# Pooled maps by algebra, a reordered convolution stage, and the last maps of pairs 6 to 15 in expert slots 1, 3, 4, 5 and 6

### What is the reference?

```python
def reference(x, ...):                      # x: (32, 64, 16, 16) float32
    x = x + _L0_conv_ref(_gn(x), ...)       # one gate: max and mean over H, 5x5 convolution, sigmoid
    x = x + _L1_conv_ref(_gn(x), ...)       # three gates b1, b2, b3, mixed by a softmax
    t = _to_tokens(x)                       # 32 x 256 tokens of 64
    t = t + _L2_attn_ref(_ln_t(t), ...)     # gated mean over a window of 16
    t = t + _L2_ffn_ref(_ln_t(t), ...)      # 8 experts, top 2, 64 -> 256 -> 64, gelu
    t = t + _L3_attn_ref(_ln_t(t), ...)     # causal softmax average over blocks
    t = t + _L3_ffn_ref(_ln_t(t), ...)
    return _from_tokens(t, x)

def _gn(v, G=32):                           # mean and variance over 2 channels x 16 x 16
    ...
def _L0_conv_ref(x, W, b):                  # x0 = x with axes 1 and 2 swapped
    z = stack([max(x0, axis=1), mean(x0, axis=1)])
    return x * sigmoid(conv(z, W) + b)
def _L1_conv_ref(x, ...):
    b1 = _gate(x.transpose(0, 2, 1, 3), w_cw)   # z = [max, mean] over H, 7x7 convolution, batch norm, sigmoid
    b2 = _gate(x.transpose(0, 3, 2, 1), w_hc)   # the same over W
    b3 = _gate(x, w_hw)                         # the same over C
    pooled = ((b1 + b2 + b3) / 3).mean(axis=(2, 3))
    wts = softmax(conv1d(pooled, w1d), axis=1)
    return (wts * stack([b1, b2, b3])).sum(axis=1)
```

### What was edited?

- The column means of the second cw pooling are no longer summed from X by TensorE; they, and the maxima, are worked out from those of the first gate: (z * g01 - g0m - mean) * rstd.
- The hc maximum is taken from X and normalised with its mean, instead of from xn; all column means for hc come from TensorE, none from GpSimd.
- VectorE updates all four groups of X; GpSimd none.
- Two of the first stage's column maxima come behind the statistics, and the group sums are split around the means.
- TensorE runs the cw convolution ahead of the first turns, and the hc convolution ahead of the other turns. The first pooled product is taken early.
- GpSimd subtracts the low halves of the weights in four pieces, after zhc.
- The last maps of pairs 6 to 15 are made in slots 1, 3, 4, 5, 6 (before: 0, 1, 2, 3, 4) and turned in 2, 4, 5, 6, 7 (before: 1 to 5).

The tables that number the semaphore counts are left out.

```diff
@@ -365,9 +360,9 @@
...
-        MAPS_AT = (("A", -2), ("B", -2), ("B", -1), ("A", 0), ("B", 0), ("A", 1), ("B", 1), ("A", 2))
-        TURN_AT = (("A", -2), ("A", -1), ("A", 0), ("B", 0), ("A", 1), ("B", 1), ("A", 2), ("B", 2))
-        TURNED = {0: 0, 2: 1, 4: 2, 6: 3, 7: 7}
+        MAPS_AT = (("A", -2), ("B", -2), ("B", -1), ("B", 0), ("B", 1), ("A", 2), ("B", 2), ("A", 3))
+        TURN_AT = (("A", -2), ("A", -1), ("A", 0), ("A", 1), ("A", 2), ("B", 2), ("A", 3), ("B", 3))
+        TURNED = {0: 0, 2: 1, 4: 2, 6: 3}
@@ -446,27 +441,14 @@
...
-            last = (slice(None), slice(BP - XG, BP), slice(None))
-            lastX = X[last].rearrange("p b (h w) -> p b h w", w=W)
-            pool.wait_ge(conv_v, CONV_V["g01"])
-            own.did(pool.tensor_tensor(lastX, lastX, bc(g01[last].unsqueeze(2), [P, XG, H, W]), ALU.mult))
-            pool.wait_ge(conv_p, CONV_P[f"xa_{NG - 1}"])
-            own.did(pool.tensor_tensor(lastX, lastX, bc(g0m[last].unsqueeze(2), [P, XG, H, W]), ALU.subtract))
-
-            first, rest = slice(0, W1_COL[1]), slice(W1_COL[1], WS_COLS)
             pool.wait_ge(conv_v, CONV_V["var1"])
...
-            half = X[:, BP // 2:, :].rearrange("p b (h w) -> p b h w", w=W)
-            n = W // 2
+            pool.wait_ge(weights_in, 16 * 7)
             pool.wait_ge(high_done, 3)
-            while n:
-                own.did(pool.tensor_tensor(colsum[n], half[:, :, :, 0:n], half[:, :, :, n:2 * n], ALU.add))
-                pool.wait_ge(conv_p, CONV_P[f"cols_{n}"])
-                half, n = colsum[n], n // 2
-
-            pool.wait_ge(weights_in, 16 * 7)
-            for cols in (first, rest):
+            pool.wait_ge(conv_v, CONV_V["zhc"])
+            for q in range(4):
+                cols = slice(q * (WS_COLS // 4), (q + 1) * (WS_COLS // 4))
                 pool.tensor_tensor(wsl[:, cols], wsf[:, cols], wsh[:, cols], ALU.subtract).then_inc(low_done, 1)
@@ -580,18 +562,17 @@
...
-            for g in range(NG):
-                channel_means(g)
-
...
                                    bias=bn[:, 0, 1:2], scale=bn[:, 0, 0:1]))
-            for g in range(NG, 2 * NG):
+            for g in range(NG):
                 channel_means(g)
...
                                    bias=bn[:, 1, 1:2], scale=bn[:, 1, 0:1]))
+            for g in range(NG, 2 * NG):
+                channel_means(g)
             act.wait_ge(conv_t, CONV_T["yhw"])
@@ -726,26 +707,29 @@
...
-            def row_means(bank, half):
+            def row_means(bank, half, rows=range(H)):
                 b = slice(half * HB, (half + 1) * HB)
-                for h in range(H):
+                for h in rows:
                     m = pe.matmul(ps[:, bank, half * HB * W:(half + 1) * HB * W], avg, X[:, b, h * W:(h + 1) * W],
...
-            def column_means(bank, half):
+            def column_means(bank, half, cols=range(W)):
                 b = slice(half * HB, (half + 1) * HB)
-                for w in range(W):
+                for w in cols:
                     m = pe.matmul(ps[:, bank, half * HB * H:(half + 1) * HB * H], avg,
...
-            def group_sums(tag, last):
+            def group_means(last):
...
+
+            def group_squares(tag):
+
@@ -762,20 +746,22 @@
...
             row_means(0, 0)
-            group_sums("0", f"st0_{BP - 1}")
             for g in range(NG // 2, NG):
                 pe.wait_ge(x_in[g], 16)
-            own.did(row_means(0, 1))
+            group_means(f"st0_{BP - 1}")
+            row_means(0, 1, range(H // 2))
+            group_squares("0")
+            own.did(row_means(0, 1, range(H // 2, H)))
             pe.wait_ge(bands_in[0], 32)
...
             pe.wait_ge(conv_v, CONV_V[f"x1_{NG // 2 - 1}"])
-            row_means(4, 0)
-            pe.wait_ge(conv_p, CONV_P[f"x1_{NG - 1}"])
-            group_sums("1", f"st1_{BP - 1}")
-            own.did(row_means(4, 1))
-            own.did(column_means(7, 0))
+            column_means(7, 0)
+            group_means(f"st1_{BP - 1}")
+            column_means(7, 1, range(W // 4))
+            group_squares("1")
+            own.did(column_means(7, 1, range(W // 4, W)))
@@ -793,16 +779,15 @@
...
-            for g in range(NG):
-                turn_maps(g)
-
...
             own.did(conv(ps[:, 5, 0:BP * W], VCW, zcw, K1, W))
-            for g in range(NG, 2 * NG):
+            for g in range(NG):
                 turn_maps(g)
...
             own.did(conv(ps[:, 7, 0:BP * W], VHC, zhc, K1, H))
+            for g in range(NG, 2 * NG):
+                turn_maps(g)
             pe.wait_ge(mhw_in, 16 * H)
@@ -843,7 +828,7 @@
...
             pe.wait_ge(high_done, 3)
-            pe.wait_ge(low_done, 2)
+            pe.wait_ge(low_done, 4)
@@ -1017,12 +1002,16 @@
...
+            def column_max(g):
+                own.did(dve.tensor_reduce(zmax[:, g * XG:(g + 1) * XG, :],
+                                          X[:, g * XG:(g + 1) * XG, :].rearrange("p b (h w) -> p b w h", w=W), AX.X, ALU.max))
+
...
                     own.did(dve.bn_stats(st[:, bp, :], X[:, bp, :]))
-                own.did(dve.tensor_reduce(zmax[:, g * XG:(g + 1) * XG, :],
-                                          X[:, g * XG:(g + 1) * XG, :].rearrange("p b (h w) -> p b w h", w=W), AX.X, ALU.max))
+                if g < NG // 2:
+                    column_max(g)
             dve.wait_ge(sc_in, 16)
@@ -1030,7 +1019,7 @@
...
-            def group_norm(tag):
+            def group_norm(tag, meanwhile):
@@ -1040,10 +1029,13 @@
...
                 own.did(dve.scalar_tensor_tensor(dev[:], dev[:], float(HW // 2), st[:, :, 2:6:3], ALU.mult, ALU.add))
+                meanwhile()
                 dve.wait_ge(conv_t, CONV_T["gv" + tag])
...
-            group_norm("0")
+            group_norm("0", lambda: column_max(2))
+            column_max(3)
+            v("zmax0_3")
@@ -1066,16 +1058,21 @@
...
             for g in range(NG):
-                if g < NG - 1:
-                    own.did(dve.tensor_tensor(part(X, g), part(X, g), over_rows(g01, g), ALU.mult))
-                    v(f"xa_{g}")
-                    own.did(dve.tensor_tensor(part(X, g), part(X, g), over_rows(g0m, g), ALU.subtract))
-                    v(f"x1_{g}")
-                else:
-                    dve.wait_ge(conv_p, CONV_P[f"x1_{g}"])
+                own.did(dve.tensor_tensor(part(X, g), part(X, g), over_rows(g01, g), ALU.mult))
+                v(f"xa_{g}")
+                own.did(dve.tensor_tensor(part(X, g), part(X, g), over_rows(g0m, g), ALU.subtract))
+                v(f"x1_{g}")
                 for bp in range(g * XG, (g + 1) * XG):
                     own.did(dve.bn_stats(st[:, bp, :], X[:, bp, :]))
-            group_norm("1")
+            own.did(dve.tensor_tensor(tmpw[:, 0], zmax[:], g01[:], ALU.mult))
+            own.did(dve.tensor_tensor(tmpw[:, 1], ps[:, 0, 0:BP * W].rearrange("p (b w) -> p b w", b=BP), g01[:], ALU.mult))
+
+            def gate_means():
+                v("cwg1")
+                own.did(dve.tensor_tensor(tmpw[:], tmpw[:], bc(g0m[:].unsqueeze(1), [P, 2, BP, W]), ALU.subtract))
+
+            group_norm("1", gate_means)
+            own.did(dve.tensor_reduce(zmax[:], X[:].rearrange("p b (h w) -> p b h w", w=W), AX.X, ALU.max))
@@ -1086,21 +1083,23 @@
...
-            own.did(dve.tensor_reduce(zmax[:], X[:].rearrange("p b (h w) -> p b w h", w=W), AX.X, ALU.max))
-
+            mb2, rb2 = (bc(a[:].unsqueeze(1).unsqueeze(3), [P, 2, BP, W]) for a in (mean, rstd))
+            own.did(dve.tensor_tensor(tmpw[:], tmpw[:], mb2, ALU.subtract))
             dve.wait_ge(conv_p, CONV_P["rstd1"])
             own.did(dve.scalar_tensor_tensor(shift[:], mean[:], -1.0, rstd[:], ALU.mult, ALU.mult))
+            v("zcm")
+            own.did(dve.tensor_tensor(zcw[:, :, :, K1 // 2:K1 // 2 + W], tmpw[:], rb2, ALU.mult))
             for bp in range(BP // 2):
...
-            v("cwmax")
+            v("hcmax")
+            v("zcw")
             own.did(dve.tensor_tensor(tmpw[:, 0], zmax[:], mb, ALU.subtract))
-            dve.wait_ge(conv_t, CONV_T["hsum1"])
-            own.did(dve.tensor_tensor(tmpw[:, 1], ps[:, 4, 0:BP * W].rearrange("p (b w) -> p b w", b=BP), mb, ALU.subtract))
-            v("zcm")
-            own.did(dve.tensor_tensor(zcw[:, 0, :, K1 // 2:K1 // 2 + W], tmpw[:, 0], rb, ALU.mult))
-            own.did(dve.tensor_tensor(zcw[:, 1, :, K1 // 2:K1 // 2 + W], tmpw[:, 1], rb, ALU.mult))
+            dve.wait_ge(conv_t, CONV_T["wsum1"])
+            own.did(dve.tensor_tensor(tmpw[:, 1], ps[:, 7, 0:BP * H].rearrange("p (b h) -> p b h", b=BP), mb, ALU.subtract))
+            v("zhm")
+            own.did(dve.tensor_tensor(zhc[:, :, :, K1 // 2:K1 // 2 + H], tmpw[:], rb2, ALU.mult))
@@ -1112,31 +1111,24 @@
...
-            dve.wait_ge(conv_s, CONV_S[f"xn_{BP - 1}"])
-            own.did(dve.tensor_reduce(zhc[:, 0, :, K1 // 2:K1 // 2 + H], xn[:].rearrange("p b (h w) -> p b h w", w=W),
-                                      AX.X, ALU.max))
```

(46 more changed lines are left out.)

### What does the profiler show before the change?

The page is one execution under the profiler, slowest core; times in us unless marked ns, Lnnn a source line. Parts: engine busy times, 40 slices in busy tenths (PEclk is TensorE's granted clock), DMA queues, the critical chain, the costliest instruction groups (busy, mean ns, idle before and its releaser), DMA issues.

```text
span 790.3 us, 13649 instructions
## 1 busy us (share of the span) xinstructions
PE 703.3 (89%) x3266; PEld 423.1 (54%) x3266; DVE 597.4 (76%) x2212; ACT 528.1 (67%) x1107; POOL 277.4 (35%) x420
## 2 busy tenths in 40 slices
PE   3577823699989999999999999999999999999996
PEld 3476622455545555555555555555555555555553
DVE  6489577788888878787878787878787878887532
ACT  0032101487767888787888888888888888888873
POOL 4435001233323434343334343433333333433321
PEclk9868955599999999999999999999999999999998
DMA  8900000000000000000000000000000000000000
GB/s 196 228 8 1 1 0 1 0 2 1 1 1 1 2 0 8 2 8 0 7 0 7 0 7 0 7 7 0 7 0 7 0 7 1 8 1 7 8 7 14
DMA packets 10248, 11.06 MB, mean 14 GB/s; under 512 B 6304, under 2 KB 8992, under 8 KB 10016
## 3 DMA queue, kind: packets, MB, share of 16 engines
q1 hardware_dynamic: 9840, 9.63, 5.1%
q10 hardware_dynamic: 368, 0.97, 0.5%
HBM read 8.50 MB, written 2.10 MB: 13 GB/s over the span
## 4 chain that ended last, share of the span: by engine, by line
PE 52%; DVE 23%; ACT 10%; issue 10%; POOL 2%; DMA 1%; ACTq 0%; DVEq 0%; POOLq 0%
PE ps L888 19%; PE ps L850 10%; PE ps L851 8%; ACT bands L659 4%; ACT wsf L621 2%; DVE ts_l L1289 2%; PE ps L757 2%; PE ps L879 2%; PE ps L944 2%; PE ps L908 2%; ACT rT L693 1%; ACT ts_l L651 1%; DVE xn L1094 1%; DVE nst_B L1247 1%; PE ps L969 1%
## 5 line engine op out<-in xcount | busy, mean ns | idle before, releaser
L621 ACT ACTIVATE wsf<-ps,b1s 128x512 f32<-128x512 f32 x512 | 331.0, 689 | 94.6 <-PE ps L851 92.6
L888 PE MATMUL ps<-wsf,w 128*64 128x512 f32 x1024 | 248.0, 605 | 1.4 <-DVE bands L1226 1.0
L1226 DVE SCALAR_TENSOR_TENSOR bands<-ps,b2s,bands 128x512 f32<-128x512 f32 x128 | 95.8, 749 | 51.8 <-PE ps L888 48.6
L480 POOL TENSOR_TENSOR gxn<-gxn,bands 128x512 f32<-128x512 f32 x64 | 82.0, 1282 | 121.6 <-DVE T L1491 65.3
L888 PEld LDWEIGHTS ps<-wsf,w 128*64 128x64 f32 x1024 | 62.8, 136 | 99.5 <-issue 83.4
L850 PE MATMUL ps<-ts_pa,wsx 128*128 128x512 f32 x256 | 108.7, 425 | 0.0
L850 PE MATMUL ps<-ts_pb,wsx 128*128 128x512 f32 x256 | 106.9, 417 | 0.0
L851 PE MATMUL ps<-ts_pa,wsx 128*128 128x512 f32 x256 | 102.2, 399 | 0.0
L851 PE MATMUL ps<-ts_pb,wsx 128*128 128x512 f32 x256 | 101.0, 394 | 0.0
L506 POOL TENSOR_TENSOR bands<-bands 128x32 f32<-128x32 f32 x32 | 8.2, 257 | 230.3 <-DVE rs L1353 230.3
L850 PEld LDWEIGHTS ps<-ts_pa,wsx 128*128 128x128 f32 x256 | 49.0, 191 | 55.1 <-ACT wsf L621 30.8
(11 more groups left out here) (231 smaller groups left out, 1140.8 us busy)
## 6 DMA issues: line engine op xcount, KB each, us to landing
wsf<-ws SPq DMA_DIRECT2D x2, 1092.0 KB, 13.8
X<-x SPq DMA_DIRECT2D x4, 512.0 KB, 7.4
out<-gxn SPq DMA_DIRECT2D x16, 128.0 KB, 1.7
bands<-taps SPq DMA_DIRECT2D x2, 496.0 KB, 9.3
mix<-sel_img ACTq DMA_DIRECT2D x1, 512.0 KB, 4.9
w<-w2a SPq DMA_DIRECT2D x1, 512.0 KB, 16.1
w<-w2b SPq DMA_DIRECT2D x1, 512.0 KB, 15.7
mhw<-hw_rows SPq DMA_DIRECT2D x16, 32.0 KB, 13.8
```

The costliest lines, as they stand in the source:

```text
L480: pool.tensor_tensor(yT[:], prod[:, 0, :] if p == 1 else yT[:], prod[:, p % 2, :], ALU.add).then_inc(added, 1)
L621: act.activation(hid[:, e // 2 % 2, e % 2, c, :], hps[e % 2][:, c, :], ACT.Gelu, bias=b1s[:, t.main[0], 2 * e + c:2 * e + c + 1]).then_inc ...
L888: m = pe.matmul(yps[h * D:(h + 1) * D, :], w2[layer][:, 2 * p + h, c, :], hid[:, p % 2, h, c, :], start=(c == 0), stop=(c == NC2 - 1))
L1226: dve.scalar_tensor_tensor(prod[:, q % 2, :], yps, b2s[:, ff, q:q + 1], wb[:, q % 2, :], ALU.add, ALU.mult).then_inc(scaled, 1)
```

### How fast was the old version?

| quantity | value |
|---|---|
| time, median of 3 | 794.82 us (792.01 to 795.84) |
| the profiled execution | 792.08 us, span 790.3 us |
| mean granted TensorE clock | 0.94 of full speed |
| busy | PE 89%, DVE 76%, ACT 67%, POOL 35% |
| chain of waits by engine | PE 52%, DVE 23%, ACT 10%, issue 10% |

### What was predicted before the run?

Two stretches were taken to bound the end: the convolution stage, engines waiting for each other until about 107 us, then the expert slots, keeping TensorE nearly full. Sum: 794.8 - 14 - 0.5 = 780.3 us, range 774 to 787.

### What happened to the run time?

Run time went down by 1.4%.

| | median | range | ratio to before |
|---|---|---|---|
| before | 794.62 us | 792.01 to 795.84 | |
| changed | 782.48 us | 781.28 to 786.05 | 0.9863 [0.9826, 0.9900] |

The change saves 12 us, 1.4%. The profiled execution of the changed kernel took 786.05 us, span 784.2 us, the slowest of the four behind the median, while that of the kernel before (792.08 us) was close to the fastest of its own. So the two traces lie 6 us apart and not 12.

The account below looks back on a forecast made before the run.

Parts of the forecast that it names:

- the delayed subtraction: Second gate: GpSimd's weight subtraction waits for zhc, so VectorE's eight normalisations take about 2.3 us instead of 11.69.
- the sum of the stage: Convolution stage: TensorE runs nearly gapless to about 80 us instead of 95; 15 us gained, less 1 for lower clock.
- the first gate: Two column maxima moved, second row means split around group sums: statistics end 3.7 us earlier, row means last, 3.3 us gained.
- the slots: Expert slots: maps leaving slots 0 and 2 save perhaps 3 us, slots 5 and 6 cost about that; net 0.5, uncertain by 3.
- the slow normalisations: Second gate, VectorE's eight normalisations beside GpSimd's subtraction; in the opposing case they are not due to GpSimd and stay, 9 us.

### Why was the prediction right, and which of its steps missed?

The prediction was 780.3 us with a range of 774 to 787 us; 782.5 us was measured, against 794.6 us before. The direction and the range held. Of its steps, the delayed subtraction and the sum of the stage held; the first gate held in size, but not in what ends last; the slots missed. That the number came so close is in part luck: with the last maps left in their old slots the new stage took 778.0 us against 794.4, a gain of 16.4 us where 14 were forecast, and the move of the maps cost 4.5 us where a gain of 0.5 was forecast. The two errors offset each other in part.

**The main cause of the gain is that GpSimd's subtraction of the low weight halves no longer runs beside VectorE's work on the path.** With only that wait added, the kernel before fell from 794.4 to 784.0 us; with only that wait taken out, the changed kernel rose from 782.5 to 791.8 us. The prediction had the mechanism: eight normalisations beside the subtraction took 11.69 us, and alone they should take 2.3 us; they took 2.67 us. The operations show how it works. The eight are not slowed alike:

```profile
L1094 DVE TENSOR_SCALAR xn<-X,mean,rstd x8: 401/403/5154, 60.1 to 71.3; 128x256 f32<-128x256 f32 x8
```

This is the view of one source line in the kernel before: minimum, median and maximum in ns, then first and last start. Six took 0.40 us and two together the rest, each until 0.15 us behind the end of one of GpSimd's two pieces (4.7 and 5.1 us long). With the subtraction early and the new order, four operations on 3 or 6 elements took 8.5 us in the same way. So what counts is not how much work stands beside GpSimd but whether any operation of this kind on the path does. The Trainium skill says it in "SBUF — State Buffer", section "Who interferes with whom": VectorE's tensor_scalar in its two-port mode, and any VectorE operation with two SBUF inputs beside a GpSimd one that reads SBUF, contend for one port pair, and "Whoever issues first gets the shared pair for the whole instruction". The traces agree: 2.40 us for an operation of 3 elements beside a piece of 2.48 us, while a tensor_reduce, which that section exempts, took 7.09 us for 4096 elements with GpSimd adding beside it, no more than four of 1024 elements without (1.85 us each in the first gate). Statistics (BATCH_NORM_STATS2) in the kernel before took 0.41 to 0.43 us each beside GpSimd's update of X, as they do alone. In one point the measurement differs from that rule, and here the measurement decides. GpSimd's power takes two inputs from SBUF as well, and it held nothing:

```profile
52.35 2.90 POOL L458 TENSOR_TENSOR rstd<-st,mhalf 128x16 f32<-128x16 f32 x1 [11.95 <-DVE bn L1081]
52.37 0.23 DVE L1083 TENSOR_TENSOR bn<-sc,bn 128x3 f32<-128x3 f32 x1
52.63 0.17 DVE L1085 TENSOR_TENSOR bn<-sc,bn 128x3 f32<-128x3 f32 x1
```

The two VectorE operations are of the kind that took 2.40 us beside a piece of the subtraction. Shown here is a hold by GpSimd's long multiplications, additions and subtractions, and not by every GpSimd operation.

**The first gate: right in size, wrong in what ends last.** The prediction moved two column maxima behind the statistics and split the second row means around the group sums; it had the statistics end 3.7 us earlier, the row means end last, and 3.3 us gained. X was updated 3.0 us earlier, and without that split slot 0 began 4.0 us later. But the variance came only 2.0 us earlier (18.77 against 20.75 us), and the row means did not end last: they ended 5.6 us earlier (20.27 against 25.83 us; 1.2 us of this is clock, as they took 4.06 us in all instead of 5.27), and the convolution then waited for GpSimd's power, which ended at 22.02 us. The convolution began 4.4 us earlier, and of this 1.4 us were lost again, since it ran partly at the half clock (6.00 us for 20 matmuls instead of 4.64). So 3.3 against 3.0 is closer than the reasoning behind it. That VectorE updates the fourth group of X at no cost was right: update and statistics took 15.4 us against 15.6.

**The sum of the stage: right.** The prediction summed TensorE's chain behind the new order to 15 us, less 1 for the clock; 13.4 us were measured at the plane gate (82.31 against 95.72 us). The clock cost 1.7 us, not 1: the cw convolution took 8.09 us instead of 6.39. The prediction priced the slow normalisations at 9 us and the first gate at 3.3, which leaves about 2 us for the algebra, the contiguous maximum and the new order. The separate runs agree: the delayed subtraction alone is worth 8.4 us at the start of slot 0 (some 1.3 us of it clock, as TensorE's row means ahead took 5.22 us instead of 6.60) and the first gate 3 to 4, so 1 to 2 us are left. From the end of the second statistics to the plane gate it was 46.4 us before, 37.7 with the subtraction alone delayed, and 36.2 in the changed kernel; it was 34.2 us in the kernel that differed from the changed one only in the slots, where the cw convolution ran at full clock (6.47 us). So the algebra and the order together gave 1.5 us in this execution and 3.5 in that one. No run tells the two apart.

**The slots: wrong.** The prediction held that taking the last maps out of slots 0 and 2 saves about 3 us and that slots 5 and 6 cost as much, a net gain of 0.5 us. The move cost 4 to 4.5 us: with it alone the kernel before went from 794.4 to 798.4 us, and without it the changed one took 778.0 instead of 782.5 us. Each term missed: 1.4 us were saved and 4.7 to 5.2 us spent, before the clock.

- Slot 0 gives nothing. It takes 20.7 us in the changed kernel without last maps in it, and 20.7 us with those of slots 3 and 5 moved to slots 0 and 2; it takes 18.6 and 18.8 us in the kernel before with and without. In the kernel before, the maps stood on the chain of waits there, and the prediction counted on a saving; without them the chain runs over TensorE and ScalarE, with the same length. The 2 us between the two kernels are clock: in the changed one a half-clock stretch of 6.8 us lay in the slot, and a group of eight matmuls took 3.68 us there instead of 1.94.
- Slot 2 gives 1.4 us (21.4 to 20.0 us).
- Slot 5 costs 2.4 to 2.9 us where the clock holds: slot 3, with the same work, took 22.5 us in the kernel before, and 22.0 with only the maps moved, against 19.6 for slots without maps. It also ends an L3 attention, whose 1.8 us stand on VectorE ahead of the same scaling; TensorE idles for 2.7 us instead of 1.2.
- Slot 6 costs 1.8 us (19.6 to 21.4 us), slot 7, with one turn more, 0.5.
- The clock comes on top. Slots 3 and 5 took 23.6 and 24.0 us in the changed kernel's trace, with the granted clock at half (1.2 GHz) for 3.4 us at the end of each gap of 2.7 us or just behind it.

With the maps kept out of the slots that end an L3 attention (0, 1, 2, 4 and 6), slots 3 and 5 took 19.6 us each and the kernel 776.7 us, against 782.5 with as many maps in slots 1, 3, 4, 5 and 6. So the place matters, with the number the same. Against the old slots (778.0 us) the intervals overlap.

### What carries over to other kernels?

Look for every long GpSimd operation that runs beside VectorE and is itself not urgent, and delay it until VectorE's list holds nothing on the path; one wait was worth 10.4 of 794.4 us here. Pieces are no substitute for the wait: with the subtraction in four pieces but early, four tiny VectorE operations each stood until a piece ended, 8.5 us in all. In a grouped row whose mean is far above what the same operation takes elsewhere, ask for minimum and maximum: a mean of 1530 ns was six of 400 and two of about 5000. Before extra work is placed in a pipeline, list for each slot what else the busy engine does ahead of the hand-over, and count an operation on the chain of waits as a saving only down to the next engine's own pace.

### What did the runs show of the hardware that was not expected?

- The length of a held-up VectorE operation followed the GpSimd piece and not its own size: operations on 3 and 6 elements took 2.40 and 2.41 us beside GpSimd's pieces of 2.48 us, and 0.17 us without. Beside GpSimd's power (2.90 us) operations on 3 elements took 0.17 to 0.23 us.
- Most of TensorE's longer gaps went with a half-clock stretch, and no short one did. In the traces of the eight kernels (before, changed and six experiments), from slot 1 up to the last slot, there were eleven gaps of 2.7 us, and a half-clock stretch of 3.4 or 6.8 us began within 5 us of the start of nine of them; behind the gaps of 0.96 to 1.2 us there was none. Most such gaps came with more than their own length: slot 3 took 22.0 and 22.5 us where no such stretch followed its gap and 23.6 to 24.7 us where one did. That this is also why executions of the changed kernel spread from 781.3 to 786.1 us is not shown, as only one of them has a trace; the mean granted clock was 0.939 in the slowest and 0.947 to 0.949 in the others.
- VectorE's maximum over 4096 elements took 7.09 us with a stride of 16 elements and 4.41 us over contiguous ones, in float32.
